# Global attention in a fused four-layer kernel: keys on partitions in place of queries

## The chip, the cores and the metric

The kernel runs on the 8 cores of one Trainium2 chip as one program. All cores execute the same instructions, each on its own part of the output. The metric is the device time in microseconds (us) of the slowest core. The engines are called as in the profile: PE is TensorE (PEld its weight loads), ACT is ScalarE, DVE is VectorE, POOL is GpSimd, SP is SyncE, which here only issues DMAs.

## The reference

Four layers follow each other on an input of 2 x 64 x 64 x 256 floats: a triangle attention (L0), a global attention (L1), a second triangle attention (L2) and a depthwise 3 x 3 convolution (L3). Only L1 is touched:

```python
xn = (x - mean) * jax.lax.rsqrt(var + LN_EPS) * ln_gamma + ln_beta
xf = xn.reshape(B, H * W, C)
q = xf @ w_q + b_q
k = xf @ w_k + b_k
v = xf @ w_v + b_v
scores = jnp.einsum('bnc,bmc->bnm', q, k) * scale
attn = jax.nn.softmax(scores, axis=-1)
out = jnp.einsum('bnm,bmc->bnc', attn, v)
proj = (out @ w_p + b_p).reshape(B, H, W, units)
return xn + proj
```

There are 4096 tokens of 256 channels in each image, and every query attends to all 4096 keys.

## The kernel before

A core needs 3135 query rows of its image (33 whole rows of 64 tokens and 33 tokens of the other 31). `global_layer` first normalises the tokens and makes queries and values group by group; then a second block of code does the attention. This second block is what changes. In it every engine runs its own list of instructions in the order in which the code is written, and semaphores (`wait_ge`, `wait_past`) order them against each other. There is no scheduler.

The 3135 queries are taken in 25 tiles (`QT`) of 128. For each tile, scores are made with queries on the partitions and keys along the free axis, in 8 chunks of 512 keys: `S` operations (L1506), 6 matmuls of 512 columns each, because every operand is split into a high and a low fp32r part and three of the four products are kept. ACT copies a chunk from PSUM to SBUF with a bias (L1545), DVE takes its maximum (L1597), and when all 8 are there ACT does the exponentials over 4 x 1024 columns (L1550), which also sum themselves. `T` operations (L1513) transpose the exponentials on PE, 4 of 128 x 128 per chunk; DVE splits them into `pT_high` (L90) and `pT_low` (L1611); `V` operations (L1522, L1525) multiply them with the values, 4 x (512 + 256) columns per chunk. The list `ORDER` interleaves the scores of the next tile with the transposes and value products of this one. POOL only does two 128 x 256 operations on the residual in a tile (L1629, L1631).

## Time and profile before

| | |
|---|---|
| time of the runs | 1820.16, 1831.07, 1869.16 us (median 1831.07) |
| span of the profiled execution, slowest core (core 5) | 1825.0 us |
| spans of the eight cores | 1802.9 to 1825.0 us |
| busy in the span | PE 89%, DVE 68%, ACT 51%, POOL 42% |

The profile is of one execution. No time of that execution beyond its span is recorded; the span of 1825.0 us lies between the lowest run and the median. The page divides the span into 40 slices of 45.6 us. Slices 17 to 31 are the global attention. "PEclk" is the clock that TensorE was granted, 9 being full. In a timeline row the first number is the start and the second the duration in us; a matmul's duration is longer than the distance to the next one, since matmuls are pipelined, so costs are read from starts.

### The profile page before, as it was taken

How to read it: one execution, taken by the hardware profiler on the slowest of the kernel's cores; microseconds unless marked ns; L12 is line 12 of the kernel's file. 1: busy time of each engine (PE TensorE's matmuls, PEld its weight loads, DVE VectorE, ACT ScalarE, POOL GpSimd, SP SyncE). 2: the span in 40 equal slices, each digit the busy share in tenths (PEclk: the TensorE clock that was granted, in tenths of full speed). 3: DMA queues.
4: the chain of work that ended last, by engine and by line, in shares of the span. 5: the costliest groups of instructions: out<-in, count | busy, mean ns of one | idle time of the engine just before them, and what ended most of it. 6: DMA issues, size and time to landing. Idle time of an engine off the chain costs nothing. (4 is left out here: it accounts for less than half of the span.)

```text
span 1825.0 us, 51063 instructions; the slowest of 8 cores (1802.9 to 1825.0 us)
## 1 busy us (share of the span) xinstructions
PE 1630.3 (89%) x21762; PEld 1370.7 (75%) x21762; DVE 1240.3 (68%) x2262; ACT 937.8 (51%) x2558; POOL 775.4 (42%) x502
## 2 busy tenths in 40 slices
PE   6988999999999976699999999999999575788886
PEld 5976787788887865578888888888888475566665
DVE  1558988898889848457666766676676323666664
ACT  3974667666766632243344334433443065567653
POOL 3758999999999954300000000000000100456650
PEclk8999999999999987999999999999999787899997
DMA  6521000000000005700000000000000320000000
GB/s 148 152 78 28 22 29 26 29 23 28 26 28 23 28 25 160 80 7 18 18 18 9 18 18 18 10 18 18 18 10 10 91 81 5 23 15 20 20 10 24
DMA packets 80719, 65.30 MB, mean 36 GB/s; under 512 B 14383, under 2 KB 78958, under 8 KB 80494
## 3 DMA queue, kind: packets, MB, share of 16 engines
q1 hardware_dynamic: 76366, 58.83, 12.2%
q10 hardware_dynamic: 4128, 3.21, 1.4%
q8 instruction: 172, 2.82, 0.6%
q14 instruction: 53, 0.43, 0.1%
HBM read 47.14 MB, written 14.87 MB: 34 GB/s over the span
## 5 line engine op out<-in xcount | busy, mean ns | idle before, releaser
L684 POOL TENSOR_TENSOR tri_work<-tri_v,tri_work 128x1024 f32<-128x1024 f32 (+1 forms) x294 | 572.3, 1975 | 232.8 <-ACT tri_psum L529 131.2
L593 DVE TENSOR_TENSOR tri_work<-tri_v,tri_psum 128x1024 f32<-128x1024 f32 (+1 forms) x490 | 491.8, 1037 | 94.2 <-PE tri_psum L377 90.5
L377 PE MATMUL tri_psum<-tri_work,tri_v_diag 128*32 128x128 f32 (+1 forms) x12544 | 366.9, 259 | 49.1 <-DVE tri_work L593 20.0
L377 PEld LDWEIGHTS tri_psum<-tri_work,tri_v_diag 128*32 128x32 f32 x12544 | 282.5, 110 | 124.9 <-POOL tri_work L684 46.8
L1545 ACT ACTIVATE global_work<-global_psum,global_work 128x512 f32<-128x512 f32 x200 | 137.3, 687 | 360.5 <-PE global_psum L1506 352.9
L1522 PE MATMUL global_psum<-global_v_parts,global_pT_high 128*128 128x512 f32 x800 | 296.5, 409 | 1.5 <-DVE global_pT_low L1611 1.5
L1597 DVE TENSOR_REDUCE global_work<-global_work 128x1 f32<-128x512 f32 x200 | 136.1, 681 | 187.6 <-ACT global_work L1545 187.6
L1631 POOL TENSOR_TENSOR global_work<-global_work,global_bp 128x256 f32<-128x256 f32 x25 | 18.6, 743 | 523.0 <-DVE results L1591 523.0
L1525 PE MATMUL global_psum<-global_v_parts,global_pT_low 128*128 128x256 f32 x800 | 224.8, 281 | 0.0
L1522 PEld LDWEIGHTS global_psum<-global_v_parts,global_pT_high 128*128 128x128 f32 x800 | 150.5, 188 | 34.2 <-issue 1.4
L1506 PE MATMUL global_psum<-global_k_high,global_q_high 128*128 128x512 f32 x400 | 167.2, 418 | 7.9 <-ACT global_work L1545 4.4
L1506 PE MATMUL global_psum<-global_k_low,global_q_high 128*128 128x512 f32 x400 | 158.3, 396 | 0.0
L1506 PE MATMUL global_psum<-global_k_high,global_q_low 128*128 128x512 f32 x400 | 158.2, 395 | 0.0
L1525 PEld LDWEIGHTS global_psum<-global_v_parts,global_pT_low 128*128 128x128 f32 x800 | 151.7, 190 | 1.0
L1611 DVE TENSOR_TENSOR global_pT_low<-global_psum,global_pT_high 128x512 fp32r<-128x512 f32 x200 | 138.3, 692 | 6.9
L90 DVE CAST global_pT_high<-global_psum 128x512 fp32r<-128x512 f32 x200 | 136.4, 682 | 4.3 <-PE global_psum L1513 4.2
L1550 ACT ACTIVATE global_work<-global_work 128x1024 f32<-128x1024 f32 x100 | 113.8, 1141 | 31.5 <-DVE global_work L1603 31.5
L1513 PE MATMUL global_psum<-eye,global_work 128*128 128x128 f32 x800 | 119.5, 272 | 3.1 <-ACT global_work L1550 2.0
L501 ACT ACTIVATE tri_psum<-tri_scores,tri_neg_max 128x64 f32<-128x64 f32 x392 | 117.5, 300 | 5.6 <-DVE tri_small L672 5.2
L1513 PEld LDWEIGHTS global_psum<-eye,global_work 128*128 128x128 f32 x800 | 98.8, 140 | 27.1 <-ACT global_work L1550 2.4
L511 ACT ACT_TABLE_LOAD x38 | 48.8, 1283 | 103.6 <-DVE tri_psum L643 103.5
L1506 PEld LDWEIGHTS global_psum<-global_k_high,global_q_high 128*128 128x128 f32 x400 | 76.0, 190 | 22.9 <-ACT global_work L1545 5.1
(228 smaller groups left out, 2863.6 us busy)
## 6 DMA issues: line engine op xcount, KB each, us to landing
x<-results SPq DMA_DIRECT2D x56, 128.0 KB, 1.7
global_x_first<-in_xq_cols SPq DMA_DIRECT2D x16, 256.0 KB, 3.2
tri_wo<-in_xk_rows SPq DMA_DIRECT2D x16, 256.0 KB, 3.7
tri_w<-in_xk_cols SPq DMA_DIRECT2D x16, 256.0 KB, 5.1
tri_work<-in_xq_rows SPq DMA_DIRECT2D x32, 128.0 KB, 2.3
tri_work<-in_xq SPq DMA_DIRECT2D x64, 64.0 KB
global_work<-qT SPq DMA_DIRECT2D x25, 128.0 KB, 2.4
global_work<-xn SPq DMA_DIRECT2D x25, 128.0 KB, 2.3
```

Source lines behind the costliest of these rows:

```text
L90: return lib.tensor_copy(to, of)
L377: mm = nc.tensor.matmul(to.rearrange("p (e j) -> p e j", e=2)[:, :, 0:W], v1_diag[:, block * 32:block * 32 + 32], two[:, a, g], start=(u = ...
L501: ins = nc.scalar.activation(psum[:, T_BANK, c * N:c * N + N], scores_i[:, r, i, :], ACT.Exp, bias=neg_max_i[:, r, i:i + 1], scale=1.0 / f ...
L593: nc.vector.tensor_tensor(prod_d[k % 2][:, 0:CU * W].rearrange("p (d j) -> p d j", d=CU), v2[:, c:c + CU, :], psum[:, A[n % 2], (c // D) * ...
L684: nc.gpsimd.tensor_tensor(prod_p[k % 2][:, 0:CU * W].rearrange("p (d j) -> p d j", d=CU), v2[:, c:c + CU, :], a_sb[n % 2][:, h * N:h * N + ...
L1506: mm = nc.tensor.matmul(psum[:, SB[c % 2], :], q_part[:, nxt % 2, k, :], k_part[:, k, keys], start=(k == 0 and at_ == 0), stop=(k == KC - ...
L1513: mm = nc.tensor.transpose(psum[:, TB[c % 2], t * P:t * P + P], rows[n % 2][:, c * BANK + t * P:c * BANK + (t + 1) * P], eye)
L1522: nc.tensor.matmul(psum[:, O[n % 2], :], pT_high[:, c % PT_SLOTS, t * P:t * P + P], v_parts[:, kt, :], start=(kt == 0), stop=False, skip_g ...
L1525: mm = nc.tensor.matmul(psum[:, O[n % 2], 0:E], pT_low[:, c % PT_SLOTS, t * P:t * P + P], v_high[:, kt, :], start=False, stop=(kt == KT - ...
L1545: nc.scalar.activation(rows[nxt % 2][:, c * BANK:(c + 1) * BANK], psum[:, SB[c % 2], :], ACT.Identity, bias=key_bias[nxt % 2]).then_inc(s[ ...
L1597: nc.vector.tensor_reduce(maxima[:, c:c + 1], rows[nxt % 2][:, c * BANK:(c + 1) * BANK], AX_X, ALU.max).then_inc(s["chunk_max"], 1)
L1611: nc.vector.tensor_tensor(pT_low[:, c % PT_SLOTS, :], psum[:, TB[c % 2], :], pT_high[:, c % PT_SLOTS, :].bitcast(F32), ALU.subtract).then_ ...
```

## The change

The attention is turned round. Queries now go in 12 blocks (`BLOCKS`) of 264 (`QB`), and the scores are made transposed: 128 keys on the partitions, 264 queries along the free axis. Two key tiles form a pair, so a block has 16 pairs (`PAIRS`) of 128 x 528 numbers, and the whole attention 192. The exponentials come out in the layout that the value product needs, and their 800 transposes are gone.

Softmax needs the maximum over the keys, which now lie on partitions. DVE keeps a running maximum over pairs (`top`, then `joined`), PE transposes it in three pieces, DVE reduces it and puts its negative on a diagonal (`make_shift`), and PE multiplies that with ones (`spread_shift`), so that the shift of each query stands on all partitions. Since the maximum is known only after the last pair, the scores of a block wait in SBUF, in a ring of 18 pair slots (`ring`, `RING`), and each is shifted (DVE, L1699), exponentiated in place (ACT, L1620), copied to a high part (ACT, L1623), and given a low part and summed by POOL (L1727, L1733) later. All engines step through one loop: at step `t` ACT fetches the scores of pair `t` (L1627) and does the exponential of pair `t - 18`, and PE makes the scores of `t` and the value product of `t - 20` (`LAG`).

```diff
-QT = -(-QUERIES // P)
+QB = 8 * REACH
+BLOCKS = -(-QUERIES // QB)
+QP = QB // 3
...
+        PAIRS = KT // 2
+        W = QB
+        AHEAD = 4
+        LAG = PAIRS + AHEAD
+        RING, PARTS = 18, 3
...
+        ring = [sb(f"ring{n}", [P, 2, W])[:, :, :] for n in range(RING)]
+        p_slots = [[sb(f"p_{what}{n}", [P, 2, W], F32R)[:, :, :] for what in ("high", "low")] for n in range(PARTS)]
...
+            wait_past(sp, s["q_low"], after(m - 1))
...
-        ORDER = "S0 T0 S1 T1 S2 V0 T2 V1 S3 T3 V2 S4 T4 V3 S5 T5 S6 T6 S7 T7 V4 V5 V6 V7".split()
...
+        O, SHIFT, MISC = 4, 6, 7
+        SUMS = W
+        STEPS = BLOCKS * PAIRS
+        s_psum = [psum[:, 2 * b:2 * b + 2, 0:W] for b in range(2)]
+        o_psum = psum[:, O:O + 2, 0:W]
+        shift = psum[:, SHIFT, 0:W]
+        maxT = psum[0:QP, MISC, 0:3 * P]
+        sums_of = psum[0:QP, O, SUMS:SUMS + 3]
+        def steps(body):
+            for t in range(STEPS + LAG + 3):
+                body(t, t if t < STEPS else None, t - LAG if 0 <= t - LAG < STEPS else None)
+        def block_end(t, lag):
+            m, p = divmod(t - lag, PAIRS)
+            return m if p == PAIRS - 1 and 0 <= m < BLOCKS else None
+        def pair_ahead(t, by):
+            v = t - LAG + by
+            return v if 0 <= v < STEPS else None
...
+                def scores(t):
+                    n, pair = divmod(t, PAIRS)
+                    if pair == 0:
+                        pe.wait_ge(s["q_low"], after(n))
+                    wait_past(pe, s["scores_copy"], after(t - 2))
+                    for half in range(2):
+                        keys = slice((2 * pair + half) * P, (2 * pair + half + 1) * P)
+                        for k in range(KC):
+                            for at_, (k_part, q_part) in enumerate(((k_high, q_high), (k_high, q_low), (k_low, q_high))):
+                                mm = nc.tensor.matmul(s_psum[t % 2][:, half], k_part[:, k, keys], q_part[n % 2][:, k, :],
+                                                      start=(k == 0 and at_ == 0), stop=(k == KC - 1 and at_ == 2))
+                    mm.then_inc(s["scores_mm"], 1)
+                def values(v):
+                    m, pair = divmod(v, PAIRS)
+                    if pair == 0:
+                        wait_past(pe, s["inv_ready"], after(m - 1))
+                    pe.wait_ge(s["p_low"], after(v))
+                    p_high, p_low = p_slots[v % PARTS]
+                    for half in range(2):
+                        kt = 2 * pair + half
+                        for c in range(2):
+                            of = slice(c * P, c * P + P)
+                            for at_, (v_part, p_part) in enumerate(((v_high, p_high), (v_low, p_high), (v_high, p_low))):
+                                mm = nc.tensor.matmul(o_psum[:, c], v_part[:, kt, of], p_part[:, half],
+                                                      start=(kt == 0 and at_ == 0), stop=(kt == KT - 1 and at_ == 2))
+                    mm.then_inc(s["pv_mm"], 1)
+                def add_sums(m):
+                    pe.wait_ge(s["summed"], after(m, PAIRS))
...
+                def turn_output(m, tiles):
...
+                def turn_maxima(n):
+                    pe.wait_ge(s["joined"], after(n))
...
+                def spread_shift(n):
+                    pe.wait_ge(s["diag_made"], after(n))
+                    wait_past(pe, s["shifted"], after(n - 1, PAIRS))
+                    nc.tensor.matmul(shift, ones[0:QP, :], joined[0:QP, :], start=True, stop=True).then_inc(s["shift_mm"], 1)
+                def body(t, now, value):
+                    if value is not None:
+                        values(value)
+                    m = block_end(t, LAG)
+                    if m is not None:
+                        add_sums(m)
+                    if now is not None:
+                        scores(now)
+                    m = block_end(t, LAG + 1)
+                    if m is not None:
+                        turn_output(m, (0, 1))
+                    m = block_end(t, LAG + 2)
+                    if m is not None:
+                        turn_output(m, (2,))
+                    n = block_end(t, 1)
+                    if n is not None:
+                        turn_maxima(n)
+                    n = block_end(t, 2)
+                    if n is not None:
+                        spread_shift(n)
+                pe.wait_ge(s["ones_made"], 1)
+                steps(body)
...
-                            nc.scalar.activation(rows[nxt % 2][:, c * BANK:(c + 1) * BANK], psum[:, SB[c % 2], :],
-                                                 ACT.Identity, bias=key_bias[nxt % 2]).then_inc(s["scores_copy"], 1)
...
+                def body(t, now, value):
+                    m = block_end(t, LAG)
+                    if m is not None:
+                        act.wait_ge(s["sums_mm"], after(m))
+                        wait_past(act, s["oT_mm"], after(m - 1, 2))
+                        nc.scalar.activation(o_sb, o_psum, ACT.Copy).then_inc(s["o_copy"], 1)
+                    e = pair_ahead(t, 2)
+                    if e is not None:
+                        act.wait_ge(s["shifted"], after(e))
+                        nc.scalar.activation(ring[e % RING], ring[e % RING], ACT.Exp, scale=scale).then_inc(s["exp_ready"], 1)
+                        act.wait_ge(s["exp_ready"], after(e))
+                        wait_past(act, s["pv_mm"], after(e - PARTS))
+                        nc.scalar.activation(p_slots[e % PARTS][0], ring[e % RING], ACT.Copy).then_inc(s["p_high"], 1)
+                    if now is not None:
+                        act.wait_ge(s["pair_max"], after(now))
+                        wait_past(act, s["summed"], after(now - RING))
+                        nc.scalar.activation(ring[now % RING], s_psum[now % 2], ACT.Copy).then_inc(s["scores_copy"], 1)
+                steps(body)
...
+                def make_shift(n):
+                    dve.wait_ge(s["bias_dot"], after(n, 3))
+                    dot = xn_dot[n % 2][0:QP]
...
+                    dve.wait_ge(s["neg_max"], after(n))
+                    nc.vector.tensor_tensor(joined[0:QP].rearrange("q (a j) -> q a j", a=3), eye[0:QP, 0:QP].unsqueeze(1).to_broadcast([QP, 3, QP]),
+                                            neg_max[0:QP].unsqueeze(2).to_broadcast([QP, 3, QP]), ALU.mult).then_inc(s["diag_made"], 1)
...
+                def body(t, now, value):
+                    n, pair = divmod(t, PAIRS)
+                    m = block_end(t, LAG)
+                    if m is not None:
+                        dve.wait_ge(s["o_copy"], after(m))
+                        nc.vector.reciprocal(inv[m % 2][0:QP], sums_of).then_inc(s["inv_ready"], 1)
+                    k = block_end(t, 2)
+                    if k is not None:
+                        make_shift(k)
+                    if now is not None:
+                        dve.wait_ge(s["scores_mm"], after(now))
+                        if pair == 0:
+                            wait_past(dve, s["joined"], after(n - 1))
+                            nc.vector.tensor_copy(top, s_psum[now % 2]).then_inc(s["pair_max"], 1)
+                        else:
+                            dve.wait_ge(s["pair_max"], after(now - 1))
+                            nc.vector.tensor_tensor(top, s_psum[now % 2], top, ALU.max).then_inc(s["pair_max"], 1)
+                        if pair == PAIRS - 1:
+                            dve.wait_ge(s["pair_max"], after(now))
+                            wait_past(dve, s["shift_mm"], after(n - 1))
+                            nc.vector.tensor_tensor(joined, top[:, 0], top[:, 1], ALU.max).then_inc(s["joined"], 1)
+                    m = block_end(t, LAG + 1)
+                    if m is not None:
+                        finish(m, (0, 1))
+                    m = block_end(t, LAG + 2)
+                    if m is not None:
+                        finish(m, (2,))
+                    d = pair_ahead(t, 3)
+                    if d is not None:
+                        dve.wait_ge(s["shift_mm"], after(d // PAIRS))
+                        dve.wait_ge(s["scores_copy"], after(d))
+                        nc.vector.tensor_tensor(ring[d % RING], ring[d % RING], shift.unsqueeze(1).to_broadcast([P, 2, W]), ALU.add
+                                                ).then_inc(s["shifted"], 1)
+                    if pair in (10, 12, 14) and n < BLOCKS:
+                        add_dot(n, (pair - 10) // 2)
+                    if pair == 2 and 1 <= n and n + 1 < BLOCKS:
+                        split_q(n + 1)
...
+                def weigh(n, a):
+                    pool.wait_ge(res_loaded[n % 2], slot_after(n, 3))
+                    wait_past(pool, s["bias_dot"], 3 * n + a)
+                    nc.gpsimd.tensor_tensor(xn_wqbk[0:QP], xn_in[n % 2][a][0:QP], wqbk[0:QP, :], ALU.mult).then_inc(s["bias_part"], 1)
+                    pool.wait_ge(s["bias_part"], after(n, 3, a + 1))
+                    nc.gpsimd.tensor_tensor(xn_in[n % 2][a][0:QP], xn_in[n % 2][a][0:QP], bp[0:QP, :], ALU.add).then_inc(s["res_ready"], 1)
+                def body(t, now, value):
+                    n, pair = divmod(t, PAIRS)
+                    e = pair_ahead(t, 2)
+                    if e is not None:
+                        m, at_ = divmod(e, PAIRS)
+                        pool.wait_ge(s["p_high"], after(e))
+                        high, low = p_slots[e % PARTS]
+                        nc.gpsimd.tensor_tensor(low, ring[e % RING], high.bitcast(F32), ALU.subtract).then_inc(s["p_low"], 1)
+                        if at_ == 0:
+                            wait_past(pool, s["sums_mm"], after(m - 2))
+                            nc.gpsimd.tensor_copy(acc[m % 2], ring[e % RING]).then_inc(s["summed"], 1)
+                        else:
+                            pool.wait_ge(s["summed"], after(e - 1))
+                            nc.gpsimd.tensor_tensor(acc[m % 2], acc[m % 2], ring[e % RING], ALU.add).then_inc(s["summed"], 1)
+                    if pair in (9, 11, 13) and n < BLOCKS:
+                        weigh(n, (pair - 9) // 2)
```

On ACT, in the middle of the attention, before: one tile's exponentials, the eight fetches, and the next tile's first exponential. `global_work` holds the score rows.

```order
L1550 ACTIVATE global_work<-global_work 128x1024 [waits global_neg_max]
L1550 ACTIVATE global_work<-global_work 128x1024 x3
L1545 ACTIVATE global_work<-global_psum,global_work 128x512 [waits global_key_bias,global_pT_mm,global_scores_mm]
L1545 ACTIVATE global_work<-global_psum,global_work 128x512 [waits global_scores_mm] x7
L1550 ACTIVATE global_work<-global_work 128x1024 [waits global_neg_max]
```

And now: exponential, high part and fetch of one step, and the beginning of the next.

```order
L1620 ACTIVATE global_ring<-global_ring 128x528 [waits global_shifted]
L1623 ACTIVATE global_p_high<-global_ring 128x528 [waits global_pv_mm,global_exp_ready]
L1627 ACTIVATE global_ring<-global_psum 128x528 [waits global_summed,global_pair_max]
L1620 ACTIVATE global_ring<-global_ring 128x528 [waits global_shifted]
L1623 ACTIVATE global_p_high<-global_ring 128x528 [waits global_pv_mm,global_exp_ready]
```

The fetch (L1627) now stands behind the high part of the older pair, and waits for `summed`, which POOL sends. On POOL, before, in the attention: the residual operations of three tiles.

```order
L1631 TENSOR_TENSOR global_work<-global_work,global_bp 128x256 [waits global_y_ready]
L1629 TENSOR_TENSOR global_work<-global_work,global_wqbk 128x256 [waits global_bias_dot,global_res_in0]
L1631 TENSOR_TENSOR global_work<-global_work,global_bp 128x256 [waits global_y_ready]
L1629 TENSOR_TENSOR global_work<-global_work,global_wqbk 128x256 [waits global_bias_dot,global_res_in1]
L1631 TENSOR_TENSOR global_work<-global_work,global_bp 128x256 [waits global_y_ready]
```

And now: low part and sum of one step, the two residual operations that stand at pair 9, and the low part of the next step.

```order
L1727 TENSOR_TENSOR global_p_low<-global_ring,global_p_high 128x528 [waits global_p_high]
L1733 TENSOR_TENSOR global_acc<-global_acc,global_ring 128x528 [waits global_summed]
L1716 TENSOR_TENSOR global_xn_wqbk<-global_residuals,global_wqbk 88x256 [waits global_bias_dot,global_res_in0]
L1718 TENSOR_TENSOR global_residuals<-global_residuals,global_bp 88x256 [waits global_bias_part]
L1727 TENSOR_TENSOR global_p_low<-global_ring,global_p_high 128x528 [waits global_p_high]
```

POOL has moved from the residual alone to two 128 x 528 operations in every step, which start behind ACT's `p_high`.

## Rows read from the trace of the kernel before

**Rows 1.** The page: busy time by engine, then busy tenths in 40 slices.
```profile
PE 1630.3 (89%) x21762; PEld 1370.7 (75%) x21762; DVE 1240.3 (68%) x2262; ACT 937.8 (51%) x2558; POOL 775.4 (42%) x502
...
PE   6988999999999976699999999999999575788886
...
POOL 3758999999999954300000000000000100456650
PEclk8999999999999987999999999999999787899997
```

**Rows 2.** Windows: PE, PEld, DVE, ACT, POOL busy us (instructions), clock, DMA share, GB/s.
```profile
800.00:1000.00 200.00, 200.00 (x1112) 169.85 (x1111) 137.26 (x262) 79.08 (x125) 10.34 (x14) 1.00 0.05 15
...
1200.00:1400.00 200.00, 200.00 (x1114) 170.06 (x1113) 137.84 (x261) 79.05 (x125) 11.05 (x15) 1.00 0.05 15
```

**Rows 3.** Timeline (start us, us): the attention's first matmul and last instructions.
```profile
769.69 0.50 PE L1506 MATMUL global_psum<-global_k_high,global_q_high 128*128 128x512 f32 x1 [3.45 <-DVE global_q_low L1562]
...
1431.44 0.48 DVE L1591 SCALAR_TENSOR_TENSOR results<-global_psum,global_work,results 128x256 f32<-128x256 f32 x1
1431.95 0.30 SPq L1483 DMA_DIRECT2D x<-results  x1
```

**Rows 4.** Timeline, TensorE inside one tile.
```profile
1001.60 0.39 PE L1506 MATMUL global_psum<-global_k_high,global_q_low 128*128 128x512 f32 x1
1001.83 0.60 PE L1513 MATMUL global_psum<-eye,global_work 128*128 128x128 f32 x4
1002.18 0.48 PE L1506 MATMUL global_psum<-global_k_high,global_q_high 128*128 128x512 f32 x1
...
1003.66 0.39 PE L1522 MATMUL global_psum<-global_v_parts,global_pT_high 128*128 128x512 f32 x1
1003.88 0.28 PE L1525 MATMUL global_psum<-global_v_parts,global_pT_low 128*128 128x256 f32 x1
1004.00 0.40 PE L1522 MATMUL global_psum<-global_v_parts,global_pT_high 128*128 128x512 f32 x1
```

**Rows 5.** Lines by form, ScalarE and VectorE, 800 to 1400 us: busy us, mean ns.
```profile
L1545 ACT ACTIVATE global_work<-global_psum,global_work 128x512 f32<-128x512 f32 x185 | 127.2, 688 | 337.1 <-PE global_psum L1506 337.1
...
L1611 DVE TENSOR_TENSOR global_pT_low<-global_psum,global_pT_high 128x512 fp32r<-128x512 f32 x186 | 128.6, 692 | 6.4
...
L1550 ACT ACTIVATE global_work<-global_work 128x1024 f32<-128x1024 f32 x92 | 104.7, 1141 | 30.2 <-DVE global_work L1603 30.2
```

**Rows 6.** Lines by form, GpSimd, whole span: xcount | busy us, mean ns.
```profile
L684 POOL TENSOR_TENSOR tri_work<-tri_v,tri_work 128x528 f32<-128x528 f32 x102 | 121.7, 1221 | 185.3 <-ACT tri_psum L529 120.1 <-PE tri_psum L377 65.1
...
L762 POOL TENSOR_TENSOR tri_queries_low<-global_x_first,tri_queries_high 128x512 fp32r<-128x512 f32 x16 | 20.8, 1300 | 34.7 <-ACT tri_queries_high L824 34.7
...
L1631 POOL TENSOR_TENSOR global_work<-global_work,global_bp 128x256 f32<-128x256 f32 x25 | 18.6, 743 | 523.0 <-DVE results L1591 523.0
...
L921 POOL TENSOR_TENSOR tri_wq_low<-tri_wq,tri_wq_high 128x512 fp32r<-128x512 f32 x1 | 1.3, 1266 | 3.9 <-ACT tri_wq_high L1013 3.9
```

**Rows 7.** Timeline, ScalarE handing over to GpSimd in the next layer.
```profile
1439.42 0.63 ACT L1013 ACTIVATE tri_wq_high<-tri_wq 128x512 fp32r<-128x512 f32 x1 [25.56 <-DMA tri_wv<-in_L_conv_Wv]
...
1440.13 1.27 POOL L921 TENSOR_TENSOR tri_wq_low<-tri_wq,tri_wq_high 128x512 fp32r<-128x512 f32 x1 [3.92 <-ACT tri_wq_high L1013]
...
1441.37 1.25 POOL L921 TENSOR_TENSOR tri_wk_low<-tri_wk,tri_wk_high 128x512 fp32r<-128x512 f32 x1
```

**Rows 8.** The page, DMA issues: count, KB each, us to landing.
```profile
global_work<-qT SPq DMA_DIRECT2D x25, 128.0 KB, 2.4
```

**Rows 9.** Windows in which TensorE has gaps (columns as Rows 2).
```profile
785.00:790.00 5.00, 3.25 (x15) 2.36 (x13) 2.95 (x7) 3.73 (x5) 0.74 (x1) 1.00 0.00 2
790.00:796.00 6.00, 4.14 (x20) 2.98 (x20) 1.79 (x3) 4.82 (x11) 0.00 (x0) 1.00 0.01 3
...
1530.00:1540.00 10.00, 4.57 (x321) 3.82 (x317) 6.00 (x12) 3.13 (x6) 0.00 (x0) 0.50 0.02 5
...
1550.00:1560.00 10.00, 4.17 (x141) 3.79 (x141) 4.35 (x11) 3.28 (x12) 0.00 (x0) 0.50 0.06 17
```

282 lines of the change are left out of this document (108 added, 174 removed).

## The prediction

> **What bounds the kernel now.** I read the page's slices first: the global attention fills slices 17 to 31, PE is in its top tenth nearly throughout, and POOL stands at 0 [rows 1]. The windows show the same sharper: PE is busy for 200.00 of 200 us at full clock, DVE for about 138, ACT for 79, POOL for 11 [rows 2]. So PE ends last in this stage, and the other three have room. The stage runs from the first score matmul at 769.69 to the last store at 1431.95, 662.3 us [rows 3]. The page's chain of waits ends after the last few tens of us and doesn't reach this stage, so the bound comes from the windows and, for the new code, from following its waits by hand.
>
> PE's price is in the distances between starts [rows 4]: 512 columns take 0.23 us, 256 columns 0.12, four transposes about 0.35 and some 0.09 more on the matmul behind them (0.32 in place of 0.23).
>
> **What the change takes away.** 200 groups of four transposes at 0.44: 88 us of PE. On DVE and ACT it takes away work that hid beside PE, worth nothing by itself.
>
> **What PE gets.** Per pair 12 score and 12 value matmuls of 264 columns. Between the 0.118 that 256 columns take and 0.23 for 512 [rows 4] I take 0.122: 24 x 0.122 = 2.93 us in a pair. The 192 pairs are 562 us. Per block there are 6 narrow matmuls for the sums, 3 + 6 transposes and the spread: at 0.09 to 0.24 each about 2.1 us, 25 in all. If PE stayed the bound, this would be about 590 us in place of 662, before the ends of the pipeline. That holds only if the others keep pace, and here the order of ACT and POOL decides.
>
> **The wait that is added.** The fetch of step `t` (L1627) waits for `summed` past `after(t - RING)`, with RING 18: the sum of pair `t - 18` must be done, since the fetch overwrites that slot. But in the same step, just ahead of the fetch, ACT does the exponential and the high part of the same pair `t - 18` (`pair_ahead(t, 2)` with LAG 20), and POOL can make its low part and its sum only after that high part. So a step is a round trip in which nothing of ACT and POOL overlaps: exponential, high part, then POOL's low part and sum, then the fetch; only then comes the next exponential. Behind the waiting fetch on ACT stands everything else of ACT. The cost of one round:
> - exponential, 128 x 528 on ACT: 1.14 us for 1024 columns [rows 5], 0.63 for a 512-column copy from SBUF [rows 7]. It lies between 0.60 and 0.75, I take 0.67.
> - high part: the same kind as the 0.63 of [rows 7], with 16 columns more: 0.63 (0.60 to 0.65).
> - low part on POOL: 1.27 for 512 columns, 1.24 from start to start [rows 7]; 1.30 where the engine has company [rows 6]. For 528 columns 1.27 (1.21 to 1.34).
> - sum on POOL: 528 columns take 1.22, over 102 instructions [rows 6]. 1.22 (1.19 to 1.29).
> - fetch from PSUM: 0.69 with a bias for 512 [rows 5], 0.63 for a plain copy: 0.65 (0.60 to 0.71).
> - handing over: ACT ended at 1440.05 and POOL began at 1440.13 [rows 7]; with two crossings and two waits on an engine's own result 0.20 (0.10 to 0.35).
>
> The sum is 4.64 us in a step, with ends of 4.30 and 5.09. PE needs 2.93 of it and waits for the rest; DVE needs two operations near 0.7 each [rows 5] and waits too. The fetch frees the score bank that PE writes two steps later, and so PE is held to the same pace.
>
> POOL's two-input work has a rule against it. By the rows one 528-column operation takes 1.22 on POOL, and the 512-column DVE operation 0.69 [rows 5, 6]. The Trainium skill, page "GPSIMD Engine Reference", section "4.1 Engine selection", sends elementwise work to VectorE and calls GpSimd about twice slower on two inputs. The rows agree, at 1.7 to 1.8 times; priced by the page's factor of two from DVE's rows, a step would come to 4.64 + 2 x 0.2 = 5.0.
>
> As to company on POOL, the rows have 1.27 and 1.30 for the same operation [rows 6]. The same page, section "1. Specifications", says that GpSimd shares its SBUF interfaces with VectorE and suffers from DVE instructions with two SBUF inputs. DVE's two operations of a step each have one input in PSUM, so by that rule the lower of the two prices holds.
>
> **The rest.** The round trip binds the 174 steps from 18 to 191: 174 x 4.64 = 807. Around it:
> - Start: the second block's queries use the one `qT`, so their load waits for the first split; 2.4 us to land [rows 8], and DVE splits them before it looks at the first scores. PE loses about 3, and I add 3 for a clock that may fall in this gap, as the slices just before the attention have it below 9 [rows 1]. Together 6.
> - Steps 0 to 17 have scores alone, 1.46 on PE, held by bank, maximum and fetch: 1.46 + 0.7 + 0.65 + 0.3 = 3.1 for two banks, so 1.6 a step: 29.
> - On the round trip in a block: the copy of the block's output stands ahead of the exponential on ACT, 0.65 x 11 = 7. The first sum of a block is a plain copy, cheaper by 0 to 0.6: 3 back. Together 4. POOL's six residual operations come two at a time, 2 x 0.74 [rows 6], in the 2.1 us in which POOL waits for fetch, exponential and high part anyway: 0. If that cover were gone they would cost 12 x 4.4 = 53.
> - PE's 2.1 per block lie in PE's new idle time of 1.7 a step: 0. The queries' loads and the residuals' have a block's time: 0.
> - Last 18 pairs: no fetch, so POOL sets the pace, 1.27 + 1.22: 45. The last value products, sums, reciprocal, transposes and three finishing operations: 5.
>
> 6 + 29 + 807 + 4 + 45 + 5 = 896 us, in place of 662: +234. The layers before and after keep their code; the memory that is laid out anew is of the same size: 0. On the profile's span, 1825 + 234 = 2059. The span stands 6 below the median of the runs; on the median 1831 + 234 = **2065 us**.
>
> **Rivals.**
> - *The clock falls.* PE would be busy some two thirds of each step with a gap of 1.7 us. For it: at 42 to 46% busy the granted clock stood at 0.50 [rows 9], its 1.2 GHz level. Against: two stretches of scores with gaps, 65% and 69% busy, were at 1.00 [rows 9], and those are nearest. At half the clock 24 matmuls take 5.6 and the step 5.8, for PE is then the bound: 174 x 1.16 = 202 more, 2267. Being full then, PE would soon get the clock back, so a part of this is likelier: at three tenths of the time a step would take 4.94 on average, +52. The page "TensorE: Matmul & The Clock Gate" of the Trainium skill, "What's actually happening", gives the low level to an array that was idle and the high one to a busy one; by that rule the short gaps between bursts speak for 1.00.
> - *The ring gives the slack that it seems to.* Other side. If the slot that the fetch waits for were one that POOL finished a step earlier, ACT (2.0 a step) and POOL (2.49, with residual 2.77) would run beside each other, and PE's 2.93 would be the bound. The sum: 6 + 29 + 172 x 2.93 (504) + 12 x 2.5 for the block ends (30) + 8 for POOL's bursts + 50 for the end = 627, or -35: 1796. One slot decides. The change reads as if 18 slots were many, which is all that speaks for it; against it, `after(t - 18)` is the sum of the pair whose high part is made in the same step. It begins to be no slower than before where a step costs 4.64 - 234/174 = 3.30 or less, and no sum of the lower bounds comes near.
> - *POOL suffers more.* With both POOL operations at 1.5 a step costs 5.15, +89 more: 2154. The highest row is 1.30.
>
> **How the numbers follow.** The forecast's case has 0.72: 174 x 4.30 + 89 = 837 gives 2006 as its lowest end, all upper ends together 5.09 give 975 and 2144; ends rarely fall together, so within it 2025 to 2110 is usual. The clock has 0.15 (2100 to 2270), POOL's company 0.07, the slack 0.04, and unforeseen mishaps 0.02. The range of 2020 to 2150 leaves out the slack case, most of a full fall of the clock, and the farthest ends, together about 2 in 10. A measurement of this kernel tells about 2% from no change. Slower by over 2% holds every case but the slack: 0.95; within 2%: 0.03; faster: 0.02.
>
> **What the changed profile would show.** The attention lasts near 896 us in place of 662. In steady state fetches (L1627) start 4.6 us apart; idle time of ACT before L1627 is put down to POOL's L1733, about 2.5 us each time; POOL's idle before L1727 to ACT's L1623, about 2 us. PE is busy for 60 to 70% at clock 1.00, with gaps of about 1.7 us before the score matmuls (L1535) that end with L1627. Matmuls of 264 columns start 0.12 apart. The last 18 steps shorten to 2.5 us. The forecast is wrong if fetches come 3 us apart (the slack), 5.8 apart with the clock at 0.50, or if a transfer or the maximum (L1684) is what ends those waits.

## The result and the profile after

The changed kernel takes 2044.85 us (median of 4 runs, 2038.46 to 2134.29). Its time is 1.1221 times that of the kernel before, with an interval of 1.1155 to 1.1287. It is slower. The forecast was 2065 us, with a range of 2020 to 2150. In some executions the cores of one die or of both are granted a lower clock and take longer, as in the one of 2134.29: the medians below hold them, the ratios, their intervals and the differences between kernels leave them out.

The profiled execution took 2041.47 us, with a span of 2039.4 on core 4 (eight cores: 2028.2 to 2039.4). The page answers to [rows 1]: the attention is now slices 15 to 31 and the start of 32 (before, 17 to 31), POOL works in it, PE stands at 7 or 8 in place of 9, and the granted clock stays near full.

```profile
PE 1674.1 (82%) x23046; PEld 1443.5 (71%) x23046; DVE 1135.6 (56%) x1977; ACT 1034.9 (51%) x2746; POOL 1279.3 (63%) x908
...
PE   6979999999999588777787777777777739588886
...
POOL 4768999999998342665665665666566830156560
PEclk8989999999999699999999999999999868579997
```

Windows of the same columns as [rows 2]. In the first two no engine is full (PE 79%, POOL 60%), and that is the sign of a chain that goes round through several engines. The third window lies behind the last fetch: there POOL is busy for 45.25 of 48 us.

```profile
1000.00:1200.00 200.00, 157.74 (x1119) 142.19 (x1117) 79.12 (x131) 80.23 (x135) 120.54 (x102) 0.97 0.05 13
1200.00:1400.00 200.00, 157.03 (x1121) 141.23 (x1122) 80.33 (x132) 80.09 (x135) 122.18 (x104) 0.98 0.05 13
...
1592.00:1640.00 48.00, 34.25 (x232) 31.33 (x233) 11.43 (x20) 21.25 (x36) 45.25 (x36) 0.91 0.02 6
```

The stage's first matmul and last stores, which answer to [rows 3]: 759.73 to 1644.94, 885 us in place of 662.

```profile
759.73 0.36 PE L1535 MATMUL global_psum<-global_q_high,global_k_high 128*128 128x264 f32 x1 [4.04 <-DVE global_q_low L1638]
...
1643.66 1.28 SPq L1511 DMA_DIRECT2D x<-results  x2
```

One step in the timeline (start, duration, engine, line; in brackets the idle time before it and who ended it):

```profile
1200.18 1.32 POOL L1733 TENSOR_TENSOR global_acc<-global_acc,global_ring 128x528 f32<-128x528 f32 x1
...
1200.27 0.51 PE L1550 MATMUL global_psum<-global_p_high,global_v_parts 128*128 128x264 f32 x2 [0.86 <-POOL global_p_low L1727]
...
1201.59 0.61 ACT L1627 ACTIVATE global_ring<-global_psum 128x528 f32<-128x528 f32 x1 [2.75 <-POOL global_acc L1733]
...
1202.10 0.64 ACT L1620 ACTIVATE global_ring<-global_ring 128x528 f32<-128x528 f32 x1
...
1202.25 0.39 PE L1535 MATMUL global_psum<-global_q_high,global_k_high 128*128 128x264 f32 x1 [0.25 <-ACT global_ring L1627]
...
1202.76 0.65 ACT L1623 ACTIVATE global_p_high<-global_ring 128x528 fp32r<-128x528 f32 x1
...
1203.49 1.30 POOL L1727 TENSOR_TENSOR global_p_low<-global_ring,global_p_high 128x528 fp32r<-128x528 f32 x1 [1.99 <-ACT global_p_high L1623]
...
1204.02 0.71 DVE L1684 TENSOR_TENSOR global_top<-global_psum,global_top 128x528 f32<-128x528 f32 x1 [3.25 <-PE global_psum L1535]
...
1204.75 1.32 POOL L1733 TENSOR_TENSOR global_acc<-global_acc,global_ring 128x528 f32<-128x528 f32 x1
```

Follow it by starts: sum 1200.18, fetch 1201.59, exponential 1202.10, high part 1202.76, low part 1203.49, next sum 1204.75. That is 1.41 + 0.51 + 0.66 + 0.73 + 1.26 = 4.57 us, and each of the five starts only when the one before it has ended or is within 0.1 us of its end. PE has its 24 matmuls inside it and idles twice, 0.86 and 0.25. DVE idles for 3.25.

The stage's waits from 900 to 1500 us (total, times, longest) name the same ring:

```profile
ACT global_ring L1627 <- POOL global_acc L1733: 343.2, 124, 3.0
DVE global_top L1684 <- PE global_psum L1535: 280.0, 115, 3.6
POOL global_p_low L1727 <- ACT global_p_high L1623: 228.2, 131, 2.5
...
PE global_psum L1550 <- POOL global_p_low L1727: 84.6, 110, 0.9
...
PE global_psum L1535 <- ACT global_ring L1627: 28.0, 103, 0.5
```

The page's groups give the durations (busy, mean ns):

```profile
L1727 POOL TENSOR_TENSOR global_p_low<-global_ring,global_p_high 128x528 fp32r<-128x528 f32 x192 | 252.6, 1316 | 315.1 <-ACT global_p_high L1623 315.1
...
L1627 ACT ACTIVATE global_ring<-global_psum 128x528 f32<-128x528 f32 x192 | 117.4, 612 | 500.2 <-POOL global_acc L1733 451.5
...
L1733 POOL TENSOR_TENSOR global_acc<-global_acc,global_ring 128x528 f32<-128x528 f32 x180 | 238.4, 1324 | 0.0
```

### The profile page after: what moved, and what is told of

Its sections match the earlier page's. It is cut to its first block and busy times, and to the rows that moved or that the text cites. A ratio compares the mean times of both kernels' runs of the same rounds, so it can differ in the third digit from the quotient of the medians.

```text
span 2039.4 us, 54234 instructions; the slowest of 8 cores (2028.2 to 2039.4 us)
## 1 busy us (share of the span) xinstructions
PE 1674.1 (82%) x23046; PEld 1443.5 (71%) x23046; DVE 1135.6 (56%) x1977; ACT 1034.9 (51%) x2746; POOL 1279.3 (63%) x908
## 5 line engine op out<-in xcount | busy, mean ns | idle before, releaser
L1727 POOL TENSOR_TENSOR global_p_low<-global_ring,global_p_high 128x528 fp32r<-128x528 f32 x192 | 252.6, 1316 | 315.1 <-ACT global_p_high L1623 315.1
L1550 PE MATMUL global_psum<-global_p_high,global_v_parts 128*128 128x264 f32 x1536 | 316.4, 303 | 154.0 <-POOL global_p_low L1727 129.0
L1550 PEld LDWEIGHTS global_psum<-global_p_high,global_v_parts 128*128 128x128 f32 x1536 | 242.6, 194 | 193.3 <-POOL global_p_low L1727 166.1
L379 PEld LDWEIGHTS tri_psum<-tri_work,tri_v_diag 128*32 128x32 f32 x12544 | 285.6, 112 | 122.5 <-POOL tri_work L686 46.7
L1627 ACT ACTIVATE global_ring<-global_psum 128x528 f32<-128x528 f32 x192 | 117.4, 612 | 500.2 <-POOL global_acc L1733 451.5
L1535 PE MATMUL global_psum<-global_q_high,global_k_high 128*128 128x264 f32 x768 | 237.1, 309 | 41.3 <-ACT global_ring L1627 37.2
L1733 POOL TENSOR_TENSOR global_acc<-global_acc,global_ring 128x528 f32<-128x528 f32 x180 | 238.4, 1324 | 0.0
L1550 PE MATMUL global_psum<-global_p_low,global_v_parts 128*128 128x264 f32 x768 | 222.7, 290 | 0.0
L1535 PE MATMUL global_psum<-global_q_low,global_k_high 128*128 128x264 f32 x768 | 221.3, 288 | 0.0
L1535 PE MATMUL global_psum<-global_q_high,global_k_low 128*128 128x264 f32 x768 | 221.0, 288 | 0.0
L1535 PEld LDWEIGHTS global_psum<-global_q_high,global_k_high 128*128 128x128 f32 x768 | 148.1, 193 | 71.2 <-ACT global_ring L1627 61.1
L1550 PEld LDWEIGHTS global_psum<-global_p_low,global_v_parts 128*128 128x128 f32 x768 | 149.1, 194 | 0.0
L1623 ACT ACTIVATE global_p_high<-global_ring 128x528 fp32r<-128x528 f32 x192 | 123.9, 645 | 18.3 <-PE global_psum L1550 12.5
L1699 DVE TENSOR_TENSOR global_ring<-global_ring,global_psum 128x528 f32<-128x528 f32 x192 | 132.1, 693 | 1.5 <-PE global_psum L1583 1.5
L1620 ACT ACTIVATE global_ring<-global_ring 128x528 f32<-128x528 f32 x192 | 122.1, 636 | 3.1 <-DVE global_ring L1699 3.1
```

Source lines behind the costliest of these rows:

```text
L379: mm = nc.tensor.matmul(to.rearrange("p (e j) -> p e j", e=2)[:, :, 0:W], v1_diag[:, block * 32:block * 32 + 32], two[:, a, g], start=(u = ...
L1535: mm = nc.tensor.matmul(s_psum[t % 2][:, half], k_part[:, k, keys], q_part[n % 2][:, k, :], start=(k == 0 and at_ == 0), stop=(k == KC - 1 ...
L1550: mm = nc.tensor.matmul(o_psum[:, c], v_part[:, kt, of], p_part[:, half], start=(kt == 0 and at_ == 0), stop=(kt == KT - 1 and at_ == 2))
L1620: nc.scalar.activation(ring[e % RING], ring[e % RING], ACT.Exp, scale=scale).then_inc(s["exp_ready"], 1)
L1623: nc.scalar.activation(p_slots[e % PARTS][0], ring[e % RING], ACT.Copy).then_inc(s["p_high"], 1)
L1699: nc.vector.tensor_tensor(ring[d % RING], ring[d % RING], shift.unsqueeze(1).to_broadcast([P, 2, W]), ALU.add).then_inc(s["shifted"], 1)
```

## The experiments

### The round trip: one place in the ring

The theory: a step costs the round trip because the fetch waits for a sum that can only be made in its own step; one place more takes that away. The rival: something else paces the steps (the number of buffers for high and low parts, the clock, POOL itself). "Missed" below says that a run came out other than was expected of it.

**parts2** (one thing changed that frees the memory for the next runs, and that should cost nothing):

```diff
-        RING, PARTS = 18, 3
+        RING, PARTS = 18, 2
```

> The changed kernel with two slots in place of three for the high and low parts; it is the control for the kernels with more ring slots, which take their memory from there. Round-trip theory: a step of the steady state is held by exponential, high part, low part, sum and fetch one after the other, and no third slot is in it: steps stay at 4.58 us and the time within 1% of the changed kernel's 2041 us. Rival, that the slots of the parts are what holds the step: each high part would wait for an earlier value product, and steps go beyond 4.8 us, the time beyond 2080.

Measured: 2043.0 us, 1.1229 times before (1.1189 to 1.1269). Its steps are 4.58 us too. It is the changed kernel's time; a third buffer for the parts is worth nothing.

**ring19**:

```diff
-        RING, PARTS = 18, 3
+        RING, PARTS = 19, 2
```

> 19 ring slots in place of 18, with two part slots for the memory. Nothing else differs: the fetch of pair t now waits for the sum of pair t-19, which POOL finished a step earlier. Round-trip theory: ACT (1.9 us of work in a step) and POOL (2.6, with residual 2.9) run beside each other, TensorE becomes the bound at 24 x 0.122 = 2.93 us and some 2.5 per block; steps of about 3.0 to 3.1, time 1775 to 1810 us, below the kernel of before. Rival, a step is long because POOL and the handing over are slow in themselves, or TensorE loses its clock: steps of 3.6 us or more, time over 1870.

Measured: 1844.08 us, ratio 1.0148 (1.0111 to 1.0185). One slot is worth 197 us against parts2. In the middle of a block fetches now come 2.92 us apart, PE's 24 matmuls, as in the sum (2.93):

```profile
933.17 0.62 ACT L1627 ACTIVATE global_ring<-global_psum 128x528 f32<-128x528 f32 x1 [0.99 <-DVE global_top L1684]
...
936.08 0.61 ACT L1627 ACTIVATE global_ring<-global_psum 128x528 f32<-128x528 f32 x1 [0.98 <-DVE global_top L1684]
```

And the fetch's wait for POOL's sum is mostly gone; what ends its waits now is the maximum, which follows PE (900 to 1300 us):

```profile
ACT global_ring L1627 <- DVE global_top L1684: 101.3, 90, 3.2
...
ACT global_ring L1627 <- POOL global_acc L1733: 30.9, 16, 2.1
```

The round trip is shown. But the time is 34 above the upper end of what I expected, and 1.5% above the kernel before where I expected less than it: a block takes 56.2 us (54.7 in some) where 16 x 2.92 are 46.7. Fewer than half of the distances between fetches (75 of 174) are within 0.08 of 2.92. Most of the loss lies in five or six steps around the block's end (4.63, 4.97, 5.3, 3.9 in place of 2.92), the rest in single steps ahead of it (3.8).

**ring20** (`RING, PARTS = 20, 2`):

> 20 ring slots and two part slots. Round-trip theory: one slot breaks the trip, the second only lets ACT run further ahead of POOL's bursts: 0 to 10 us less than with 19 slots, 1770 to 1805 us. Rival, slack counts slot by slot: as much again as from 18 to 19 would be gained, or half of it.

Measured: 1852.96 us, ratio 1.017 (1.0113 to 1.0228). Missed as a time (1770 to 1805), for ring19's reason: blocks are 54.6 to 57.4 us. The second slot brings nothing, so the ring isn't what costs at the block's end.

**dve_sum**: the ring stays at 18, but the sum goes to DVE, so the trip has a POOL operation less. The fetch gets a wait for the low part too.

```diff
+                        wait_past(act, s["p_low"], after(now - RING))
...
-                            nc.gpsimd.tensor_tensor(acc[m % 2], acc[m % 2], ring[e % RING], ALU.add).then_inc(s["summed"], 1)
+                            nc.vector.tensor_tensor(acc[m % 2], acc[m % 2], ring[e % RING], ALU.add).then_inc(s["summed"], 1)
```

> The changed kernel, 18 and 3 slots, with the sum over the exponentials on VectorE in place of POOL; the fetch then waits for that sum and for POOL's low part. Round-trip theory: the sum leaves the trip, since it runs beside the high and low parts: a step of 4.58 - 1.32 = 3.3 us, 174 x 1.3 = 225 us less, time about 1815 (1795 to 1850). Rival, VectorE and POOL hold each other up when VectorE reads two inputs from SBUF (in the changed kernel a 128x264 maximum of two SBUF tiles took 1.60 us beside POOL and 0.43 with POOL idle): the sum would end only after the low part, steps of 3.9 to 4.3, time 1930 to 1990.

Measured: 1848.31 us, ratio 1.0179 (1.0136 to 1.0222). The step is 3.34, 1.24 less than 4.58, near the 1.32 of one POOL sum. With 18 slots the trip still binds, at its new length.

### The block's end

In ring19 this is the timeline at a block's end, on DVE and POOL:

```profile
956.38 0.71 DVE L1684 TENSOR_TENSOR global_top<-global_psum,global_top 128x528 f32<-128x528 f32 x1 [1.19 <-PE global_psum L1535]
956.78 1.32 POOL L1733 TENSOR_TENSOR global_acc<-global_acc,global_ring 128x528 f32<-128x528 f32 x1
...
957.12 3.83 DVE L1688 TENSOR_TENSOR global_joined<-global_top 128x264 f32<-128x264 f32 x1
958.06 1.33 POOL L1727 TENSOR_TENSOR global_p_low<-global_ring,global_p_high 128x528 fp32r<-128x528 f32 x1
...
959.36 1.30 POOL L1733 TENSOR_TENSOR global_acc<-global_acc,global_ring 128x528 f32<-128x528 f32 x1
...
961.01 0.53 PE L1577 MATMUL global_psum<-eye,global_joined 128*88 128x128 f32 x3 [0.93 <-DVE global_joined L1688]
...
964.29 1.30 POOL L1733 TENSOR_TENSOR global_acc<-global_acc,global_ring 128x528 f32<-128x528 f32 x1
964.39 1.22 DVE L1655 TENSOR_TENSOR global_neg_max<-global_xn_dot,global_with_bias 88x3 f32<-88x3 f32 x1
965.55 1.30 POOL L1727 TENSOR_TENSOR global_p_low<-global_ring,global_p_high 128x528 fp32r<-128x528 f32 x1
965.64 1.49 DVE L1657 TENSOR_TENSOR global_joined<-eye,global_neg_max 88x264 f32<-88x264 f32 x1
966.80 1.50 POOL L1733 TENSOR_TENSOR global_acc<-global_acc,global_ring 128x528 f32<-128x528 f32 x1
```

The join of the two halves of the maximum takes 3.83 us; its shortest in this trace, 0.43, is the first, when POOL had no sums yet. It runs past three POOL instructions in a row and ends when POOL's last has ended (960.66). Everything of the next block hangs on it: the transposed maxima, the shift (five small DVE operations, up to 1.49 us each), the spread, and with them the exponentials.

The last five lines show a second, shorter kind of wait. POOL works without a pause there too, from 963.00 to 968.29, but the negative of the maximum (1.22, and 0.16 where nothing holds it) and the diagonal (1.49, and 0.43) each wait only for the one POOL operation that runs as they start (they end at 965.61 and 967.13, POOL's operations at 965.59 and 966.85), and then get in.

Two theories. *The chain is too late*: give the shift a step more and take it out of the maxima's way. *DVE is held up beside POOL*: take away either POOL's unbroken work or what makes a DVE instruction collide with it.

**late_shift** (20 slots, one step later, and the shift made behind the maximum instead of ahead of it):

```diff
-        AHEAD = 4
+        AHEAD = 5
...
-                    n = block_end(t, 2)
+                    n = block_end(t, 3)
```

> 20 ring slots, two part slots, the sum still on POOL, and the shift given one step more: the value pipeline starts a step later (AHEAD 5), TensorE spreads the shift a step later, and VectorE makes it behind the maximum and the shifting of its step, not ahead of them. With 19 slots a block took 56.2 us where 16 steps of 2.92 are 46.8, and TensorE waited for the diagonal (22 us in 400) and the joined maximum (8). Theory, the 9.4 us at a block's end are TensorE's and the fetch's wait for VectorE's chain of small operations: blocks of 50 to 52 us, time 1785 to 1805. Rival, they are POOL's bursts (residual operations) or the output's turn: blocks stay at 55 or more, time within 10 us of 1844.

Measured: 1867.18 us, ratio 1.0273 (1.0257 to 1.0288). Missed: blocks are 58.1. The join still takes 3.83, and PE waits for the diagonal as before (24.1 us from 900 to 1300, 21.9 in ring20). More time in the order doesn't help. The 19 us on top of ring20 go with the clock: from 900 to 1300 us it is 0.94 here and 0.98 there, and PE's longest wait for the diagonal is 3.5 us here and 2.7 there.

**ring20_dve_sum** (20 slots, and the sum on DVE as above):

> 20 ring slots, two part slots, and the sum on VectorE; the shift as in the changed kernel. With both parts of the round trip relieved, TensorE's 2.93 is the bound of a step; POOL is busy for 1.3 of it, so VectorE's operations on SBUF are held up less often: blocks of 50 to 52 us. The last 18 steps fall from POOL's 2.6 to TensorE's 1.5: 20 us less. Time 1770 to 1795. Rival, VectorE is the new bound, 0.7 + 0.7 + 0.94 in a step and 7 per block, and its sum stretches beside POOL: steps of 3.1 or more, time over 1810.

Measured: 1795.9 us, ratio 0.9884 (0.9848 to 0.992), about 1% below the kernel before. Blocks are 51.0, the join is down to 0.68, and in the last steps the pace is 1.97 in place of 2.5. POOL now rests between its operations.

**late_shift_dve_sum** (both):

> Both of these together: 20 slots, sum on VectorE, shift a step later. Theory, TensorE has little left to wait for but the block's own extra work: blocks of 49 to 51 us, time 1755 to 1785, below the kernel of before by 2 to 3.5%. Rival, the two edits remove the same wait twice: no less than the better one of them alone.

Measured: 1801.73 us, ratio 0.9884 (0.9856 to 0.9911). Missed: the later shift adds nothing to the sum on DVE (blocks of 51.2 us).

**late_shift_dve_last** (late_shift, with the sum of the last block alone on DVE, to price the end of the stage):

> As the kernel with the late shift, sum on POOL, but in the last block on VectorE, where POOL alone sets the pace since TensorE has only value products: 18 steps of 2.6 become 18 of 1.5, 20 us less than the late shift alone. Rival, VectorE's sum and POOL's low part hold each other up in those steps: less than 8 us gained.

Measured: 1864.29 us, ratio 1.0268 (1.0234 to 1.0303). Missed: 2 us in place of 20. The steps behind the last fetch do shorten, from 2.55 to alternating 1.8 and 2.14, not to 1.5, and the stage is 6 us shorter (median of the cores 704.6 against 711.1). That is the rival that was named: most of DVE's sums last 1.2 to 1.4 us there, where one alone lasts 0.71.

These say that POOL's unbroken work costs something, not how. The next runs leave POOL's work as it is and change only the operands of small DVE instructions.

**ring19_quiet**: the join reads one operand, and the row's maximum, its sum with the bias and its negative lie in PSUM.

```diff
-        row_max, with_bias, neg_max = (sb(k, [P, 3])[:, :] for k in ("row_max", "with_bias", "neg_max"))
+        row_max, with_bias, neg_max = (psum[:, 6, W + 8 * k:W + 8 * k + 3] for k in range(3))
...
-                            nc.vector.tensor_tensor(joined, top[:, 0], top[:, 1], ALU.max).then_inc(s["joined"], 1)
+                            nc.vector.tensor_reduce(joined, top.rearrange("p h w -> p w h"), AX_X, ALU.max).then_inc(s["joined"], 1)
```

> 19 ring slots as before, sum on POOL, shift as in the changed kernel, but VectorE's block-end operations no longer read two inputs from SBUF: the two halves of the maximum are joined by a reduction over one input, and the three small vectors (maximum, with bias, negative) lie in PSUM. In the 19-slot kernel the joining took 3.83 us for 128x264 beside POOL's back-to-back work, the diagonal 1.49, the small ones 1.22 and 0.86. Theory, POOL keeps two-input VectorE work waiting until its own queue of operations has a gap, and that is the 9.4 us of a block's end: joining 0.6 to 0.8 us, small ones 0.2, blocks of 51 to 52 in place of 56.2, time 1785 to 1805 in place of 1844. Rival, the chain is hidden and the loss lies with POOL's residual bursts: durations fall, blocks stay above 55, time within 10 us of 1844.

Measured: 1871.82 us, ratio 1.0245 (1.0144 to 1.0345). Missed as a time, but the edited instructions all fell: join 0.73, small ones 0.16, diagonal 0.42. What rose is the one in front of them that still has all its operands in SBUF, an addition of a constant to 88 x 3 numbers:

```profile
969.77 1.33 POOL L1727 TENSOR_TENSOR global_p_low<-global_ring,global_p_high 128x528 fp32r<-128x528 f32 x1
...
970.46 4.45 DVE L1648 TENSOR_SCALAR global_xn_dot<-global_xn_dot,global_bqbk 88x3 f32<-88x3 f32 x1
...
971.05 1.34 POOL L1733 TENSOR_TENSOR global_acc<-global_acc,global_ring 128x528 f32<-128x528 f32 x1
...
972.34 1.30 POOL L1727 TENSOR_TENSOR global_p_low<-global_ring,global_p_high 128x528 fp32r<-128x528 f32 x1
...
973.59 1.30 POOL L1733 TENSOR_TENSOR global_acc<-global_acc,global_ring 128x528 f32<-128x528 f32 x1
...
974.84 0.55 DVE L1650 TENSOR_REDUCE global_psum<-global_psum 88x3 f32<-88x384 f32 x1
...
976.37 1.25 PE L1583 MATMUL global_psum<-global_joined,global_ones 88*128 88x264 f32 x2 [3.91 <-DVE global_joined L1657]
```

It starts at 970.46 and is done when POOL runs dry, at 974.89. POOL ran dry because ACT's exponentials wait for this very chain: here the hold ends only when it has stopped everybody. In ring19 the same addition lasted 0.21, since it came where POOL was idle, behind the long join (962.72 to 962.93). PE is idle for 3.91 us, and pays twice, as the windows show (the column behind the five engines is the granted clock):

```profile
972.00:974.00 2.00, 0.45 (x4) 0.24 (x2) 2.00 (x1) 0.00 (x0) 2.00 (x3) 1.00 0.00 0
974.00:976.00 2.00, 0.00 (x0) 0.00 (x0) 1.83 (x5) 0.00 (x0) 0.89 (x1) 0.92 0.00 0
976.00:978.00 2.00, 1.64 (x5) 1.43 (x6) 1.28 (x3) 0.61 (x1) 0.00 (x0) 0.50 0.00 0
978.00:980.00 2.00, 2.00 (x11) 2.00 (x10) 0.36 (x1) 0.65 (x1) 0.00 (x0) 0.50 0.00 0
980.00:982.00 2.00, 2.00 (x11) 2.00 (x10) 0.00 (x0) 0.64 (x1) 0.93 (x1) 0.50 0.01 4
982.00:984.00 2.00, 2.00 (x17) 2.00 (x16) 1.18 (x2) 0.44 (x1) 0.96 (x2) 0.88 0.01 4
```

Behind the gap the clock is at 0.50 for about 6 us. In ring19 PE has two shorter waits there in place of one; from 900 to 1300 us they add up to 29.4 us there and to 27.5 here. But the clock is 0.98 there where this kernel's is 0.95; that goes with ring19's being the faster of the two, and no run took the clock's part alone.

**ring19_quiet2**: the addition writes to PSUM too. The sum with the bias goes back to SBUF, but one of its operands, the row's maximum, is in PSUM.

```diff
-                    nc.vector.tensor_scalar(dot, dot, bqbk[0:QP, :], None, ALU.add).then_inc(s["key_bias"], 1)
+                    nc.vector.tensor_scalar(biased[0:QP], dot, bqbk[0:QP, :], None, ALU.add).then_inc(s["key_bias"], 1)
...
-                    nc.vector.tensor_tensor(with_bias[0:QP], row_max[0:QP], dot, ALU.add).then_inc(s["row_max"], 1)
+                    nc.vector.scalar_tensor_tensor(with_bias[0:QP], dot, bqbk[0:QP, :], row_max[0:QP], ALU.add, ALU.add).then_inc(s["row_max"], 1)
```

> The kernel with 19 places and the two instructions already put right at the block's end (the join over one input, the small results in PSUM), and now the third as well: the addition of the constant to three columns writes to PSUM, so that no instruction between the join and the shift's diagonal is one with all its operands in SBUF, except one of three columns that reads the row maximum from PSUM. In the kernel before this one that addition took 4.29 us on average where it had taken 0.22 when the join in front of it had waited. If VectorE's instructions with all operands in SBUF are held up behind GpSimd's stream of work and only those, it takes about 0.2 us here, the wait doesn't move on to a further instruction, the chain from the last score matmul of a block to the shift's matmul is about 4 us shorter, blocks last 51 to 52 us in place of 56 to 57, and the time is 1785 to 1815. If whichever small instruction stands first behind the join waits for GpSimd's current work to end (for a hand-over between the engines and not for the port), one of them again shows 3 to 4 us, the blocks stay at 56, and the time is 1840 to 1875. If the loss at the block's end is made of the low steps of the ring with 19 places, the small instructions fall to 0.2 us and the blocks still stay above 55.

Measured: 1826.06 us. As a whole it is no faster than the kernel before: in each of its nine runs cores 4 to 7 were granted a mean clock of 0.81 to 0.91, against 0.95 on cores 0 to 3, and no run here tells why. So I read it on cores 0 to 3: they span 1776.5 to 1795.4 us (median 1786 of 36), where the cores of the kernel before at the same clock span 1803.3 to 1824.3 (median 1814). The stage lasts 635.6 to 637.4 us on them, against 705.4 to 709.6 in ring19_quiet and 686.2 to 695.3 in ring19. The blocks last 50.6 us, and the same place in a block reads, on core 0:

```profile
995.02 1.37 POOL L1728 TENSOR_TENSOR global_p_low<-global_ring,global_p_high 128x528 fp32r<-128x528 f32 x1
...
995.74 0.21 DVE L1649 TENSOR_SCALAR global_psum<-global_xn_dot,global_bqbk 88x3 f32<-88x3 f32 x1
...
996.33 1.35 POOL L1734 TENSOR_TENSOR global_acc<-global_acc,global_ring 128x528 f32<-128x528 f32 x1
...
997.54 0.62 PE L1584 MATMUL global_psum<-global_joined,global_ones 88*128 88x264 f32 x2
```

The same addition beside the same POOL work takes 0.21 where it took 4.45, PE's spread no longer waits, and a block is down from 56 or 57 us to 51; 4 us above 46.7 are left. The operands' place decides whether an instruction is held at all: with the same ring and the same order none is, and the rival of a hand-over between the engines would have moved the wait on once more. For how long one is held, it matters too what POOL does when it starts: the addition from SBUF to SBUF took 0.21 in ring19, 1.20 in late_shift and 4.45 in ring19_quiet.

**late_shift_quiet** (late_shift with ring19_quiet's edit):

> The same replacement in the kernel with 20 slots and the shift a step later, which came out at 1867, 20 us slower than without the later shift. Theory, the later shift only moved the two-input operations to where POOL works without a gap; with them gone it costs nothing and TensorE waits less: 1780 to 1800. Rival, the extra step of lag or the order on VectorE costs in itself: it stays 15 us or more above the 19-slot kernel with the same replacement.

Measured: 1818.1 us, ratio 0.9949 (0.9912 to 0.9986). Missed as a time (1780 to 1800), but it is 49 less than late_shift (ratio 1.0273), by the operands of a few small instructions. In this order the addition stands further back and lasts 0.59, in an execution whose mean clock was 0.80; so no length of its blocks is given here.

### The best version

**ring20_dve_sum_quiet** (20 slots, sum on DVE, ring19_quiet's edit):

> The fastest kernel so far (20 slots, sum on VectorE, 1796) with the same replacement. There the joining already took 0.70 us and the diagonal 0.43, as POOL has gaps in each step; with_bias still took 0.91. Theory: 0 to 1 us less a block, 1780 to 1796. Rival, the stage is held by something else at the block's end that this touches: more than 15 us less.

Measured: 1791.81 us, ratio 0.9817 (0.9755 to 0.9879). It is faster than the kernel before, by 1.2 to 2.5%: blocks of 50.3 us. As a time it can't be told from ring20_dve_sum (1791.81 and 1790.47 at full clock), but the stage is shorter on every core, 628.7 against 636.6 in the median. DVE's sum reads two SBUF operands and so is itself held up, 0.89 on average where most last 0.70 or 0.71, in both kernels; it is cheap, since POOL there has one operation in a step and rests after it.

## Why the prediction was right, and where it was wrong

**The wait** was the one named, its step measured at 4.58 us in place of 4.64, and ring19 shows that one slot makes it. Its terms, by starts: the exponential 0.66 (0.67 forecast), the high part 0.65 (0.63), the low part 1.26 (1.27). The sum was mis-sized at 1.22 (1.19 to 1.29): it lasts 1.32, above the 1.22 of the same shape in [rows 6] and outside its bounds. The fetch was mis-sized the other way: it lasts 0.61, and the exponential starts 0.51 behind it, since starts overlap ends (0.65 forecast). The handings-over are 0.08 and 0.09 (0.20 for both). Two errors of 0.10 and 0.14 nearly cancel, and so the nearness of 4.58 to 4.64 is in part luck.

**The sum of the stage**: start and fill 32.9 (759.73 to the fetch of step 17 at 792.67), forecast 35; the 174 steps to the last fetch at 1590.58, 797.9, forecast 811 with the block's extras; from there to the end 54.4, forecast 50. Together 885, forecast 896. The extras were forecast at 4 and are within 1: the copy of the output adds 0.5 to one step in 16, and the first sum of a block, a copy, takes 0.7 off the one ahead of it. The slowest core's span grew by 214 and not by the stage's 223: the layer before began the attention 7 us earlier on the same core (767.18 before, 759.73 after), which no run here explains.

**The last steps** were forecast at 2.49 and are 2.53 to 2.58, the time of POOL's two operations.

**PE's signature** was misread. I forecast it 60 to 70% busy with one gap of 1.7 ahead of the scores. It is 79% busy (157.74 of 200), with 0.86 ahead of the value matmuls, ended by POOL's low part, and 0.25 ahead of the scores, ended by the fetch. The 63% came from starts (2.93 of 4.64), while the page counts a pipelined matmul of 0.28 until its end, although the next starts after 0.12. And the value matmuls stand ahead of the scores on PE, so their wait for the low part takes most of the gap; I had followed only the fetch.

**The clock** stood at 0.97 to 1.00 from 900 to 1590 us. The rival that had it fall is out for this kernel. The page "TensorE: Matmul & The Clock Gate" of the Trainium skill, "What's actually happening", gives the low level to an idle array. The trace agrees at 0.86 us gaps (no fall), and ring19_quiet shows the other side, 0.50 behind a gap of 3.91.

**POOL's company.** The low part came out at the lower price, 1.26 by starts, and the sum did not. Company isn't what parts them. The 1.30 of [rows 6], which the prediction put down to company, is 1.30 in the 29 of its 48 instructions that ran beside a DVE one and 1.29 in the other 19; in the changed kernel the sum lasts 1.32 with or without DVE work beside it. What makes it 0.10 longer than the 1.22 of the same shape stays open. I had asked only what DVE does to POOL; what the runs show is what POOL does to DVE, and it costs most at the block's end. In the changed kernel ten of the twelve joins already take 1.6 us, which the round trip hides.

**The slack rival** had the right step (2.93; ring19 2.92) and the wrong price: 1796 against 1844. Its sum for the stage was 627 us, and ring19's stage lasts 695 (766.98 to 1462.3). The term for block ends was 2.5 us each; ring19 has 56.2 - 46.7 = 9.5. So the term was 7 too small in each block: 12 x 7 = 84 more, and the other terms were 16 too dear. Had the change come with 19 slots, the forecast of that case would have had the wrong sign.

## What to carry to other kernels

Where a ring has as many slots as the lag between write and use, look for the pair whose last reader runs in the very step that wants the slot: then two engines alternate in place of overlapping, no engine is full, and one slot more lets them overlap. Here it was worth 197 us, as much as taking a whole POOL operation out of the trip (1844.08 and 1848.31). Compare the sum of one trip with the busiest engine's step before anything else. And where GpSimd works without a break, keep the small VectorE instructions on a critical chain off elementwise work from SBUF to SBUF: put one operand in PSUM, or give the large GpSimd operation to VectorE.

## What the hardware showed that I had not expected

An elementwise VectorE instruction with all its operands in SBUF can wait through several GpSimd operations, whatever its own size: 128 x 264 with two inputs took 3.83 us in place of 0.43, and 88 x 3 with one input and a constant 4.45 in place of 0.21 (6.7 once). GpSimd ended three operations during the first, four during the second and six during the longest, and each ended only when GpSimd had nothing left to do. But others were let in between two GpSimd operations that followed each other without a pause: in ring19 all eleven of the negatives (1.22) and of the diagonals (1.49) from the second block on waited for one operation each. The reduction over one SBUF input (0.73) and the instructions of the shift and the maximum with an operand in PSUM stayed at their lengths. With one GpSimd operation a step the join took 0.68 on average.

The Trainium skill, page "SBUF — State Buffer", section "SBUF: two separate sides", calls the port pair shared by VectorE and GpSimd an exclusive lock: a VectorE instruction in a 2-port mode or with two SBUF inputs and one of GpSimd's exclude each other for a whole instruction. Here the traces agree on which instructions are held. On how long, the negative and the diagonal agree, with one operation's wait each, and GpSimd's sum behind the diagonal took 1.50 in place of 1.30. The join and the addition don't: they were passed over by two or more further operations. What decides between one operation's wait and several stays open; no run here was made for it.
